# Last-stage additions of a routed-expert kernel: from VectorE and GpSimd to VectorE, TensorE and ScalarE

## The edit

GpSimd's loop is dropped. For the first tile of a batch, TensorE adds `resid` and the two pair sums in PSUM by three matmuls with the identity, and ScalarE copies the sum out to `total` and stores it. For the other two tiles VectorE makes the pair addition, the choice addition and the addition of `resid`, spread over three steps of its loop.

```diff
@@ -124,6 +124,11 @@
 def sends_before(j):
 
     return sum(i < j and i % DEEP == j % DEEP for i in EXPERT_SLOTS)
+
+
+def added_before(n):
+
+    return n - n // NT - 1
 
 
 def build(nc, xT_d, convw_d, vec_d, cols_d, qkb_d, wqkv_d, wo_d, gate_d, w13_d, w2_d, out_d):
@@ -263,8 +268,8 @@
 
         total = sb("total", [128, SUMMED, D])
         yc = sb("yc", [128, GATHERED, TOPK, D])
-        pair_sum = sb("pair_sum", [128, 2, 2, D])
-        choice_sum = sb("choice_sum", [128, SUMMED, D])
+        pair_sum = sb("pair_sum", [128, NT, 2, D])
+        choice_sum = sb("choice_sum", [128, 2, D])
 
         work, ex, mx, pv = ps("work"), ps("ex"), ps("mx"), ps("pv")
 
@@ -307,6 +312,7 @@
         y_ready, y_scaled, place_chain, place_ready = sem("y_ready"), sem("y_scaled"), sem("place_chain"), sem("place_ready")
         yc_in = [sem(f"yc_in{i}") for i in range(GATHERED)]
         pair_ready, choice_ready, total_ready = sem("pair_ready"), sem("choice_ready"), sem("total_ready")
+        sum_ready, total_copied = sem("sum_ready"), sem("total_copied")
         out_sent = [sem(f"out_sent{i}") for i in range(SUMMED)]
 
         evac = {name: sem(f"{name}_evacuated") for name in PER_BATCH}
@@ -869,6 +875,16 @@
                     slots_table((n - 8) // 2, 1)
             expert_out(SLOTS - 1)
 
+            pe.wait_ge(y_scaled, SLOTS)
+            for b in range(B):
+                pe.wait_ge(pair_ready, NT * b + 1)
+                if b >= 2:
+                    pe.wait_ge(total_copied, b - 1)
+                pe.matmul(work[:, b % 2, 0:D], ident[:], resid[:, NT * b, :], start=True, stop=False)
+                for i in range(2):
+                    mm = pe.matmul(work[:, b % 2, 0:D], ident[:], pair_sum[:, 0, i], start=False, stop=(i == 1))
+                mm.then_inc(sum_ready, 1)
+
 
         @block.scalar
         def _(act):
@@ -1061,7 +1077,14 @@
 
             for n in range(B * NT):
                 b, t = n // NT, n % NT
-                act.wait_ge(total_ready, n + 1)
+                if t == 0:
+                    act.wait_ge(sum_ready, b + 1)
+                    if n >= SUMMED:
+                        act.wait_ge(out_sent[n % SUMMED], out_parts(n))
+                    nc.scalar.activation(total[:, n % SUMMED, :], work[:, b % 2, 0:D], ACT.Copy).then_inc(total_copied, 1)
+                    act.wait_ge(total_copied, b + 1)
+                else:
+                    act.wait_ge(total_ready, added_before(n) + 1)
                 row, even = T * b + 128 * t, ROWS[t] // 16 * 16
                 act.dma_start(out_d[row:row + even], total[0:even, n % SUMMED, :]).then_inc(out_sent[n % SUMMED], 16)
                 if even < ROWS[t]:
@@ -1446,26 +1469,41 @@
                     slots_table((n - 8) // 2, 1)
             scale(SLOTS - 1)
 
+
             def pairs(n):
-                r, i = ROWS[n % NT], n % GATHERED
+                t, i = n % NT, n % GATHERED
+                r = ROWS[t]
                 dve.wait_ge(yc_in[i], 16 * (n // GATHERED + 1))
-                nc.vector.tensor_tensor(pair_sum[0:r, n % 2], yc[0:r, i, 0:2], yc[0:r, i, 2:4], ALU.add).then_inc(pair_ready, 1)
+                if n >= NT and t == 0:
+                    dve.wait_ge(sum_ready, n // NT)
+                if n >= NT and t:
+                    dve.wait_ge(choice_ready, added_before(n) - 1)
+                nc.vector.tensor_tensor(pair_sum[0:r, t], yc[0:r, i, 0:2], yc[0:r, i, 2:4], ALU.add).then_inc(pair_ready, 1)
 
             def choices(n):
-                r = ROWS[n % NT]
+                t, k = n % NT, added_before(n)
+                r = ROWS[t]
                 dve.wait_ge(pair_ready, n + 1)
+                if k >= 2:
+                    dve.wait_ge(total_ready, k - 1)
+                nc.vector.tensor_tensor(choice_sum[0:r, k % 2, :], pair_sum[0:r, t, 0], pair_sum[0:r, t, 1],
+                                        ALU.add).then_inc(choice_ready, 1)
+
+            def totals(n):
+                k, r = added_before(n), ROWS[n % NT]
+                dve.wait_ge(choice_ready, k + 1)
                 if n >= SUMMED:
-                    dve.wait_ge(total_ready, n - SUMMED + 1)
-                nc.vector.tensor_tensor(choice_sum[0:r, n % SUMMED, :], pair_sum[0:r, n % 2, 0], pair_sum[0:r, n % 2, 1],
-                                        ALU.add).then_inc(choice_ready, 1)
-
-            for n in range(B * NT):
-                if n >= 2:
-                    dve.wait_ge(choice_ready, n - 1)
-                pairs(n)
-                if n:
+                    dve.wait_ge(out_sent[n % SUMMED], out_parts(n))
+                nc.vector.tensor_tensor(total[0:r, n % SUMMED, :], choice_sum[0:r, k % 2, :], resid[0:r, n, :],
+                                        ALU.add).then_inc(total_ready, 1)
+
+            for n in range(B * NT + 2):
+                if n < B * NT:
+                    pairs(n)
+                if 1 <= n <= B * NT and (n - 1) % NT:
                     choices(n - 1)
-            choices(B * NT - 1)
+                if n >= 2 and (n - 2) % NT:
+                    totals(n - 2)
 
 
         @block.gpsimd
@@ -1609,14 +1647,6 @@
                     pool.wait_ge(position_ready, B)
                 if j >= SENDS_AT and (j - SENDS_AT) % 2 == 0 and (j - SENDS_AT) // 2 < NT * TOPK:
                     send(n2s[1], (j - SENDS_AT) // 2, late_sent)
-
-            for n in range(B * NT):
-                r = ROWS[n % NT]
-                pool.wait_ge(choice_ready, n + 1)
-                if n >= SUMMED:
-                    pool.wait_ge(out_sent[n % SUMMED], out_parts(n))
-                nc.gpsimd.tensor_tensor(total[0:r, n % SUMMED, :], choice_sum[0:r, n % SUMMED, :], resid[0:r, n, :],
-                                        ALU.add).then_inc(total_ready, 1)
 
 
 # ---- launch: one core; the host only lays the arrays out ----
```

## The computation

```python
h = tok(x)                                   # 8 x 371 x 256
h = h + attention(layernorm(h))
# experts: each row picks 4 of 16, weighted; one shared expert for all rows
moe_out = einsum('ted,te->td', eout, combine)
h = h + (moe_out + shared)(layernorm(h))
```

## The kernel as it stood

| | before |
|---|---|
| time, median of 3 (lowest to highest) | 715.1 us (714.01 to 715.34) |
| profiled execution's own time / its span | 712.47 us / 710.7 us |
| busy over the span: PE, DVE, ACT, POOL | 83%, 68%, 47%, 58% |
| last stage, first load issued to last store issued | 661.75 to 705.08 us |
| chain that ended last, from 660 us on: POOL total / issue / loads of yc / DVE, both lines | 44.9% / 13.0% / 12.5% / 9.0% |
| granted TensorE clock in the last stage (TensorE idle) | 0.50 |
| ACT copy of 128x256 out of PSUM (rowsT), mean | 384 ns |
| store of a total, issue to landing, median | 5.7 us |

### One profiled run, no edit

One profiled execution on the slowest core, in us unless ns is written; L12 is line 12 of the kernel. 1 busy time (PEld: TensorE's weight loads), 2 busy tenths in 40 slices (PEclk: granted clock), 3 DMA queues, 4 the chain that ended last, 5 costly groups with the idle time before them and its releaser, 6 DMA issues.

```text
span 710.7 us, 14796 instructions
## 1 busy us (share of the span) xinstructions
PE 590.7 (83%) x4416; PEld 441.9 (62%) x4416; DVE 483.1 (68%) x1712; ACT 335.0 (47%) x837; POOL 414.1 (58%) x643
## 2 busy tenths in 40 slices
PE   5957999998999989889889779998999999999000
PEld 4633655755656656557545458787889999998000
DVE  3456775786776867867867555476766777777495
ACT  1301454463463453543646255457566777776000
POOL 5330354534875956848938365546677666666474
PEclk9867999999999999999999999999999999999555
DMA  5263505717348156265189423335596555552795
GB/s 167 71 145 78 132 13 134 194 46 165 93 106 179 58 123 155 63 144 131 54 173 336 140 92 87 113 93 180 178 299 180 168 162 147 171 169 67 271 412 197
DMA packets 65503, 104.54 MB, mean 147 GB/s; under 512 B 13544, under 2 KB 52407, under 8 KB 65041
## 3 DMA queue, kind: packets, MB, share of 16 engines
q1 hardware_dynamic: 48673, 73.96, 39.0%
q0 software_dynamic: 11840, 24.98, 10.2%
q10 hardware_dynamic: 4912, 4.65, 2.0%
HBM read 60.21 MB, written 44.95 MB: 148 GB/s over the span
## 4 chain that ended last, share of the span: by engine, by line
PE 42%; POOL 14%; DVE 13%; issue 5%; ACT 3%; DMA 1%; ACTq 0%; SPq 0%; POOLq 0%; DVEq 0%
PE ex L838 13%; PE pv L846 7%; PE work L818 4%; POOL expert_rows L1520 4%; PE pv L615 4%; POOL total L1618 3%; PE mx L838 3%; PE work L651 2%; POOL P L1531 2%; DVE nmax L1176 2%; POOL rstd L1553 1%; DVE nmax L1179 1%; POOL hcur L1540 1%; PE work L631 1%; POOL resid L1548 1%
## 5 line engine op out<-in xcount | busy, mean ns | idle before, releaser
L1604 POOL DMA_INDIRECT results<-scaled,place_i x108 | 105.4, 976 | 59.9 <-issue 41.7
L1520 POOL DMA_INDIRECT expert_rows<-n,row_i x96 | 101.8, 1060 | 20.5 <-issue 18.7
L838 PE MATMUL ex<-rowsT,w_now 128*128 128x128 f32 x816 | 108.7, 276 | 3.0 <-ACT rowsT L1021 1.2
L838 PEld LDWEIGHTS ex<-rowsT,w_now 128*128 128x128 f32 x816 | 99.2, 192 | 5.8 <-issue 4.1
L1531 POOL TENSOR_SCALAR_AFFINE_SELECT P<-P 128x256 f32<-128x256 f32 x128 | 52.8, 412 | 63.0 <-ACT P L899 61.7
L1176 DVE TENSOR_REDUCE nmax<-mx 128x1 f32<-128x371 f32 x128 | 68.8, 538 | 21.2 <-PE mx L585 20.4
L846 PE MATMUL pv<-w,hidden 128*128 (+1 forms) x264 | 79.8, 384 | 2.4 <-DVE scaled L1417 1.5
L1021 ACT ACTIVATE rowsT<-work 128x256 f32<-128x256 f32 x132 | 50.6, 384 | 48.0 <-PE work L818 47.5
L897 ACT ACTIVATE P<-ex 128x371 f32<-128x371 f32 x128 | 60.8, 475 | 26.1 <-PE ex L600 24.5
L1038 ACT ACTIVATE w_now<-w 128x512 f32 x108 | 67.4, 624 | 7.2 <-PE ex L838 5.3
L1384 DVE TENSOR_TENSOR hidden<-silu,ex 128x128 f32<-128x128 f32 x108 | 31.1, 288 | 44.7 <-ACT silu L1050 44.6
(11 more groups left out here) (210 smaller groups left out, 1330.4 us busy)
## 6 DMA issues: line engine op xcount, KB each, us to landing
rows<-expert_rows SPq DMA_DIRECT2D x108, 134.5 KB, 2.2
yc<-results SPq DMA_DIRECT2D x24, 512.0 KB, 10.9
qk_scratch<-qkp SPq DMA_DIRECT2D x16, 576.0 KB, 3.9
Qs<-qk_scratch SPq DMA_DIRECT2D x96, 96.0 KB, 3.2
w<-w_in SPq DMA_DIRECT2D x3, 2176.0 KB
Ks<-qk_scratch SPq DMA_DIRECT2D x16, 288.0 KB, 5.0
Ks<-qk_scratch SPq DMA_DIRECT2D x16, 192.0 KB, 5.4
expert_rows<-n SPq DMA_DIRECT2D x24, 128.0 KB, 4.4
```

Of the source, the lines that this page charges most:

```text
L838: mm = pe.matmul(hid_place(j)[:, units], w, rowsT[:, j % 2, 128 * c:128 * (c + 1)], start=(c == 0), stop=(c == KC - 1))
L1520: nc.gpsimd.indirect_dma_start(out=expert_rows, out_offset=bass.IndirectOffsetOnAxis(ap=row_i[0:ROWS[t], n:n + 1], axis=0), in_=n2[0:ROWS[ ...
L1604: nc.gpsimd.indirect_dma_start(out=results, out_offset=bass.IndirectOffsetOnAxis(ap=place_i[:, u:u + 1], axis=0), in_=scaled[:, u, :], in_ ...
```

## A guess before measuring

The prediction took the DMA transfers to bound the last stage: 1.1 us until VectorE waits for them plus 0.8 us behind the last load, with some tenths more, made 715.1 - 2.5 = 712.6 us, range 708.0 to 714.8.

## On the chip

Change in run time: -1.0%.

The changed kernel took 707.77 us (median of 6 runs, 705.61 to 709.41) beside 714.86 us for the kernel before: a ratio of 0.9898, 95% interval 0.988 to 0.9916, so 6.0 to 8.6 us less. The profiled executions stand 6.0 us apart: 712.47 us and 706.47 us, spans of 710.7 us and 704.7 us. The last stage begins at the same moment in both, with the first load's issue at 661.7 us. What follows took 48.98 us before (661.746 to 710.724) and 43.02 us after (661.710 to 704.726), so the whole difference of these two executions lies in the last stage and the program's end.

The account below looks back on a forecast made before the run.

Parts of the forecast that it names:

- The transfers take back most of VectorE's saving: Last stage: VectorE alone would save 8 us, but DMA engines already busy at 414 GB/s would take most of it back.
- the case that the transfers follow VectorE: Last stage: the transfers are not the limit and speed up with VectorE, giving 707 us; chance one in six.
- The terms of the sum: End of last stage: 1.1 us until VectorE waits for the transfers, plus 0.8 us behind the last load; together 1.9 us.
- some tenths: Last stage: a small extra saving if the transfers gain a little, taking the forecast saving to 2.5 us.
- TensorE hides: Last stage: TensorE's three matmuls by the identity have 4.7 us a batch and should add no time.
- The way to a slower time: Last stage: stores a tile later make VectorE wait for a free output buffer and hold back loads; about 718 us.

## Looking back

### Why the prediction was wrong

The time fell by 7.1 us in the medians (6.0 us between the profiled executions), where 2.5 us were forecast: the direction was right, and the measured 707.8 us lies just under the range of 708.0 to 714.8 us.

*The transfers take back most of VectorE's saving: right.* By its own additions alone, VectorE could have saved 8 us over 24 tiles. A tile still came every 1.58 us, VectorE waited for 22 of 24 loads where it had waited for 4, and the DMA engines moved 412 GB/s at a share of 1.04, as before. With the bytes of each load halved the last stage fell by 6.5 us more. The outcome of about 707 us had been reserved for the case that the transfers follow VectorE; it came although they did not.

*The terms of the sum: right in size.* The sum had two terms: how far VectorE's last pair addition can move forward before it waits for its load, and how much less time the additions behind it take. The first was forecast at 1.1 us and was 1.15 us. For the second, the additions from there on took 2.03 us, forecast as 2.4 at most, after 3.14 us before: a saving of 1.1 us instead of 0.8. The two came to 2.26 us, where the sum had 1.9 and rounded up to 2.5 us with some tenths that it took from no row. Up to SyncE's end, just behind the last store's landing, the stage shrank by 2.2 us.

*What failed: the sum ended at the last addition.* It took what follows that addition as the same before and after, whichever engine makes it, and so put the end of the program at nothing without a reason. Before, the program did not end with its last store: the store had landed and SyncE, which waits for it, was done at 706.75 us, and the program ended at 710.72 us, because GpSimd's closing drain, the instruction with which its queue ends the program, lasted until 710.49 us, 6.14 us beyond its last addition. **This is the main cause of the measured gain: taking the last addition off GpSimd hid its drain behind the last stage, 3.76 of the 6.0 us between the profiled executions.** With one addition of 24 given back to GpSimd, the last one, its drain was exposed again: the kernel took 711.81 us, 4.0 us more than the changed kernel's median, and the program ended 4.08 us behind SyncE instead of 0.21. With only the last five additions taken from GpSimd and the other 19 left to it, the drain fell under VectorE's last tiles and the stage, from first load to program end, was 5.1 us shorter than before; this kernel took 709.57 us beside 714.03 us. The other 2.2 of the 6.0 us are the two terms above. A hint stood in the profile of before: the last store was issued by 705.08 us, the last stores landed 1.7 us after their issue, and the span was 710.7 us; some 4 us at the end belonged to nothing in the sum.

*TensorE hides: right.* Its three matmuls took 3.13 us of a batch's 4.8 us in the stretch from 690 to 695 us, at a granted clock of 0.50, which is 1.2 of 2.4 GHz. They also bought little: with all 24 additions on VectorE and none on TensorE the kernel took 709.26 us on the chip on which the changed one took 708.51 us, with intervals that overlap almost wholly, and its last stage was 0.4 and 1.1 us longer in two pairs of traces.

*The way to a slower time (later stores, so that VectorE waits for a free output buffer and loads are held back): not seen.* The first store went out 1.4 us later (669.7 us instead of 668.3) and stores took longer to land (median 7.1 us instead of 5.7), and ScalarE waited for one of them, 4.3 us at the very end, beside VectorE's wait for the last load. VectorE waited for loads alone.

What stays open is about 1 us: the changed kernel's median gain is 7.1 us in the first comparison and 6.0 in the second, and the traces account for 6.0. The form with all additions on VectorE gained 2.0 to 4.9 us in one comparison and 4.2 to 7.9 in another. The first load of the last stage was issued anywhere from 660.7 to 666.0 us in the eight profiled executions, behind the same code; that could account for both, but no run shows it. Why GpSimd's drain lasts 6.1 us is open too.

### What to carry to other kernels

Look at what stands between the last store's landing and the end of the span before pricing the last stage: an engine's closing drain can be the end of the program, as GpSimd's was here, and then the thing to move is that engine's *last* instruction, not its share of the work. Before counting on a faster engine in a loop of loads, compute the bytes of a turn by its time; if that is the rate the stretch already runs at with the DMA engines fully busy, the gain is only the consumer's lag behind the loads. When the time comes out as a rejected alternative had said, look at the trace before believing that alternative.

### What the runs showed of the hardware

GpSimd's closing drain ended 6.12 to 6.14 us behind GpSimd's last work in all eight traces, whether that was an addition or an indirect DMA, and whether GpSimd had been busy to the end or had made a single addition after 41 us of idling. SyncE's took 7 ns, ScalarE's 232 to 234 ns.

Beside each other, VectorE's short addition went from 0.42 to 0.95 us and GpSimd's from 0.72 to 1.23 us: each grew by about half a microsecond. The Trainium skill, "GPSIMD Engine Reference", section 1. Specifications, says that GpSimd shares its SBUF interfaces with VectorE and contends with VectorE instructions that have two SBUF inputs; the trace agrees, with 0.95 against 0.42 us for the same addition. In the trace of the kernel before it is the addition that begins second that grows:

```profile
669.38 0.72 POOL L1618 TENSOR_TENSOR total<-choice_sum,resid 128x256 f32<-128x256 f32 x1 [1.10 <-DVE choice_sum L1459]
669.52 1.13 DVE L1452 TENSOR_TENSOR pair_sum<-yc 128x512 f32<-128x512 f32 x1 [0.21 <-DMA yc<-results]
...
694.85 0.69 DVE L1452 TENSOR_TENSOR pair_sum<-yc 128x512 f32<-128x512 f32 x1
694.89 1.23 POOL L1618 TENSOR_TENSOR total<-choice_sum,resid 115x256 f32<-115x256 f32 x1 [0.36 <-DVE choice_sum L1459]
695.46 0.95 DVE L1459 TENSOR_TENSOR choice_sum<-pair_sum 128x256 f32<-128x256 f32 x1
```

GpSimd's, begun first, kept its 0.72 us and the pair addition grew to 1.13; with the pair addition first, that one kept its 0.69 us, GpSimd's grew to 1.23 and the choice addition, begun inside it, to 0.95. So the two engines seem to take turns rather than slow each other down evenly.

Without GpSimd, VectorE turned a whole tile of three additions in 1.27 us (703.63 to 704.90 us in the kernel with the last five additions moved to VectorE), less than the 1.53 us that their durations add up to, since one begins before the record of the one before it ends.

From 675 to 695 us the last stage ran at 409 to 412 GB/s, loads and stores together, in every form with full loads, whoever added. The Trainium skill, "DMA: Bandwidth & Descriptors", section Specifications, gives 435 GB/s as the ceiling of the fabric; the trace's 412 GB/s stands at 95% of it.
